# Causal attention with a laid-down order of matmuls, two heads per exponential and shared banks for the narrow rows of maxima

**Profiler page.** How to read it: one execution, slowest core, us unless ns; L and a number is a source line. 1 busy time by engine, 2 the same in 40 slices (tenths; PEclk the granted TensorE clock), 3 DMA queues, 4 the chain that set the end, 5 groups by cost and what they waited for, 6 DMA issues and landing times. The chain is left out here.

```text
span 1027.7 us, 12729 instructions
## 1 busy us (share of the span) xinstructions
PE 824.6 (80%) x4306; PEld 515.1 (50%) x4306; DVE 630.9 (61%) x1272; ACT 413.9 (40%) x852; POOL 196.2 (19%) x352
## 2 busy tenths in 40 slices
PE   2526898898669976899888699766999999838797
PEld 1422333322558853333323579655556666536676
DVE  6787777650865477777742678745327674256575
ACT  4032366667432151466665454244112222124453
POOL 1533111322010021121231000010502222200053
PEclk9856699989879986799988899876999999969899
DMA  7107210000000056300000600089311111030001
GB/s 238 41 9 241 68 57 2 2 2 1 1 1 1 1 175 209 100 26 1 2 1 1 119 1 1 1 285 377 114 47 33 51 42 42 26 129 1 1 1 41
DMA packets 49524, 63.97 MB, mean 62 GB/s; under 512 B 12502, under 2 KB 34774, under 8 KB 49462
## 3 DMA queue, kind: packets, MB, share of 16 engines
q1 hardware_dynamic: 47590, 58.05, 18.3%
q0 software_dynamic: 1872, 5.13, 1.4%
HBM read 50.30 MB, written 15.51 MB: 64 GB/s over the span
## 5 line engine op out<-in xcount | busy, mean ns | idle before, releaser
L731 DVE TENSOR_REDUCE at0mx<-at0ps_s 128x1 f32<-128x128 f32 (+7 forms) x128 | 92.4, 754 | 36.7 <-PE at0ps_s L633 35.9
L731 DVE TENSOR_REDUCE at1mx<-at1ps_s 128x1 f32<-128x128 f32 (+7 forms) x128 | 92.3, 754 | 35.2 <-PE at1ps_s L633 34.1
L707 ACT ACTIVATE at0probs<-at0ps_e 128x512 f32<-128x512 f32 (+3 forms) x192 | 85.0, 493 | 52.7 <-PE at0ps_e L657 51.6
L707 ACT ACTIVATE at1probs<-at1ps_e 128x512 f32<-128x512 f32 (+3 forms) x192 | 84.8, 492 | 53.2 <-PE at1ps_e L657 52.1
L990 PE MATMUL f2ps<-gu_raw,f2xT_b 128*128 x184 | 82.9, 593 | 1.0 <-ACT f2xT_b L1065 1.0
L1083 ACT ACTIVATE f2sg<-f2ps 128x512 f32<-128x512 f32 x31 | 18.5, 598 | 134.1 <-PE f2ps L990 100.9
L632 PE MATMUL at0ps_s<-ks,qs 96*128 96x512 bf16 (+3 forms) x192 | 59.6, 371 | 10.8 <-DVE at0mx L731 6.1
L632 PE MATMUL at1ps_s<-ks,qs 96*128 96x512 bf16 (+3 forms) x192 | 58.9, 368 | 11.6 <-DVE at1mx L731 6.0
L657 PE MATMUL at1ps_e<-qs,ks 99*128 99x512 bf16 (+3 forms) x192 | 58.7, 356 | 3.8 <-ACT at1probs L707 2.1
L657 PE MATMUL at0ps_e<-qs,ks 99*128 99x512 bf16 (+3 forms) x192 | 58.3, 350 | 4.0 <-ACT at0probs L707 2.1
L720 POOL TENSOR_SCALAR_AFFINE_SELECT at1probs<-at1probs 128x128 f32<-128x128 f32 x128 | 36.6, 292 | 127.9 <-ACT at1probs L707 125.9
(11 more groups left out here) (391 smaller groups left out, 1823.1 us busy)
## 6 DMA issues: line engine op xcount, KB each, us to landing
gu_raw<-in_L_ffn_w_gate_up SPq DMA_DIRECT2D x8, 1024.0 KB, 12.7
scratch<-parts SPq DMA_DIRECT2D x8, 768.0 KB, 3.9
qs<-scratch SPq DMA_DIRECT2D x48, 128.0 KB, 2.7
ks<-scratch SPq DMA_DIRECT2D x48, 128.0 KB, 2.8
dn_raw<-in_L_ffn_w_down SPq DMA_DIRECT2D x8, 512.0 KB, 12.1
f2x_in<-slots_in SPq DMA_DIRECT2D x23, 129.0 KB, 2.1
slots_in<-in_c_empty SPq DMA_DIRECT2D x1, 2944.0 KB, 17.2
traw<-in_L_ffn_w_gate_up SPq DMA_DIRECT2D x1, 2048.0 KB, 11.9
```

The source lines that it names most:

```text
L707: act.activation(probs[:, u % NP, 0:n], ps_e[:, u % TB, 0:n], ACT.Exp, scale=HD ** -0.5).then_inc(exp_done, 1)
L731: dve.tensor_reduce(mx[:, p % 2, j, t:t + 1], ps_s[:, i % 2, 0:keys_of(n)], AX.X, ALU.max).then_inc(s_red, 1)
```

**Old kernel.**

- median of three runs: 1035.24 us (1034.73 to 1035.29)
- profiled execution: 1029.49 us, its span 1027.7 us
- TensorE busy: 824.6 us, 80% of the span
- VectorE busy: 630.9 us, 61%
- ScalarE busy: 413.9 us, 40%
- GpSimd busy: 196.2 us, 19%
- granted TensorE clock, mean: 0.882 of full speed

**Task.**

```python
qn = _layernorm(q, ln_g, ln_b)
kn = _layernorm(k, ln_g, ln_b)
scores = jnp.einsum('bhqd,bhkd->bhqk', qn, kn) / jnp.sqrt(jnp.asarray(hd, x.dtype))
causal = jnp.tril(jnp.ones((C, C), bool))
scores = jnp.where(causal, scores, jnp.finfo(scores.dtype).min)
w = jax.nn.softmax(scores, axis=-1)
a = jnp.einsum('bhqk,bhkd->bhqd', w, v)
```

**Change tried.** TensorE's order in the attention stage becomes a list that a small model computes when the program is built: at each step the model takes whichever of the next unit of maxima, the next scores and the next values can start first by its clocks of the engines. The scores of two heads go to two neighbouring banks, and one exponential on ScalarE and one cut on GpSimd serve both. The maxima of the later half of queries are taken as a unit of 512 earlier keys and one of the rest, which VectorE joins with one more operation per phase; units of 128 and 256 keys take four and two heads in one bank with one reduction. The maxima have three banks of 512 in turn, the scores two pairs of banks.

```diff
+STEPS = [(p, kt) for p, (_, qc) in enumerate(PHASES) for kt in range((qc + 1) * TILES)]
+FIRST_STEP = [STEPS.index((p, 0)) for p in range(len(PHASES))]
+PAIR = 2
+PAIRS = len(STEPS) * GH // PAIR
+
+
+def queries_of(s):
+
+    p, kt = STEPS[s]
+    qc = PHASES[p][1]
     lo = max(qc * CH, kt * P)
+    return lo, (qc + 1) * CH - lo, lo == kt * P
...
+def maxima_of(p):
+    work = []
+    for t in range(TILES):
+        if PHASES[p][1] == 1:
+            work += [(p, t, j, 1, 0, CH) for j in range(GH)]
+        width = (t + 1) * P
+        heads = CH // width
+        work += [(p, t, j, heads, PHASES[p][1] * CH, width) for j in range(0, GH, heads)]
+    return work
+MAXIMA = [x for p in range(len(PHASES)) for x in maxima_of(p)]
+MAXIMA_UP_TO = [sum(x[0] <= p for x in MAXIMA) for p in range(len(PHASES))]
+ROW_LAG, MAX_BANKS, SCORE_PAIRS, PROBS = 2, 3, 2, 8
+def with_rows():
+    items = [("max", n) for n in range(len(MAXIMA))]
+    for p in range(len(PHASES)):
+        items.insert(min(MAXIMA_UP_TO[p] + p + ROW_LAG, len(items)), ("rows", p))
+    return items
+ITEMS = with_rows()
+def order_of_products():
+    signal, place, split, late = 0.1, 3.2, 1.15, 1.0e9
+    now = vector = scalar = pool = 0.0
+    free, split_at, placed, exp_at, ready, summed, copied, stood = {}, {}, {}, {}, {}, {}, {}, {}
+    pair = item = step = done = 0
+    rows, order = [], []
+    def advance():
+        nonlocal scalar, pool, done
+        while True:
+            s = done // (GH // PAIR)
+            if rows and rows[0][0] <= done:
+                _, p, i, at = rows.pop(0)
+                scalar = max(scalar, at) + 0.25
+                free[i], placed[p] = scalar + signal, scalar + signal + place
+            elif done in stood and (s < 2 or s - 2 in summed):
+                p = STEPS[s][0]
+                if p > 0 and s == FIRST_STEP[p] + 1 and done % (GH // PAIR) == 1 and p - 1 not in copied:
+                    scalar = copied[p - 1] = max(scalar, summed[FIRST_STEP[p] - 1]) + 0.6
+                scalar = max(scalar, stood[done], summed[s - 2] if s >= 2 else 0) + 0.17 + 0.86e-3 * PAIR * queries_of(s)[1]
+                exp_at[done] = ready[done] = scalar + signal
+                if queries_of(s)[2]:
+                    pool = max(pool, scalar + signal) + 0.41
+                    ready[done] = pool + signal
+                done += 1
+            else:
+                return
+    while pair < PAIRS or item < len(ITEMS) or step < len(STEPS):
+        advance()
+        starts = {}
+        if item < len(ITEMS):
+            starts["max"] = free.get(item - MAX_BANKS, 0 if item < MAX_BANKS else late)
+            if ITEMS[item][0] == "rows":
+                starts["max"] = max(starts["max"], split_at.get(ITEMS[item][1], late))
+        if pair < PAIRS:
+            s = pair // (GH // PAIR)
+            p = STEPS[s][0]
+            starts["scores"] = exp_at.get(pair - SCORE_PAIRS, 0 if pair < SCORE_PAIRS else late)
+            if pair == FIRST_STEP[p] * GH // PAIR:
+                starts["scores"] = max(starts["scores"], placed.get(p, late))
+            if s - step > 2:
+                starts["scores"] = late
+        if step < len(STEPS) and (step + 1) * GH // PAIR <= pair:
+            p = STEPS[step][0]
+            starts["values"] = max(ready.get(step * GH // PAIR + i, late) for i in range(GH // PAIR))
+            if p > 0 and step == FIRST_STEP[p]:
+                starts["values"] = max(starts["values"], copied.get(p - 1, late))
+        kind = min(starts, key=lambda k: max(starts[k], now))
+        assert starts[kind] < late
+        now = max(now, starts[kind])
+        slow = 2 if now < 22 else 1
+        if kind == "scores":
+            now += slow * PAIR * (0.01 + 0.43e-3 * queries_of(pair // (GH // PAIR))[1])
+            stood[pair] = now + 0.22
+            order.append((kind, pair))
+            pair += 1
+        elif kind == "values":
+            now += slow * (0.2 + 1.67e-3 * queries_of(step)[1])
+            summed[step] = now + 0.22 + signal
+            order.append((kind, step))
+            step += 1
+        else:
+            what, n = ITEMS[item]
+            if what == "max":
+                p, t, j, heads, lo, width = MAXIMA[n]
+                now += slow * (0.44e-3 * heads * width + (0.065 * heads if lo == PHASES[p][1] * CH else 0.005))
+                vector = max(vector, now + 0.22) + 0.15 + 1.05e-3 * heads * width
+                free[item] = vector + signal
+                if n + 1 == MAXIMA_UP_TO[p]:
+                    vector += split
+                    split_at[p] = vector + signal
+            else:
+                now += slow * 0.17
+                rows.append((pair, n, item, now + 0.22))
+            order.append(("item", item))
+            item += 1
+    return order
+ORDER = order_of_products()
+MAXIMA_BY = [sum(kind == "max" for kind, _ in ITEMS[:i + 1]) for i in range(len(ITEMS))]
+ROWS_BEFORE = [sum(kind == "scores" for kind, _ in ORDER[:ORDER.index(("item", ITEMS.index(("rows", p))))]) for p in range(len(PHASES))]
...
-        ps_s = pb("ps_s", [P, 2, N])
-        ps_e = pb("ps_e", [P, TB, CH])
+        ps_s = pb("ps_s", [P, MAX_BANKS, CH])
+        ps_e = pb("ps_e", [P, SCORE_PAIRS, PAIR, CH])
...
+            def max_scores(i, n):
+                p, t, j, heads, lo, width = MAXIMA[n]
+                g, qc = PHASES[p]
+                if qc == 0 and (n == 0 or MAXIMA[n - 1][0] < p):
                     pe.wait_ge(m.stacked, (g + 1) * STACK_SIGNALS)
                 free(i)
+                qt, last = qc * TILES + t, lo == qc * CH
+                for h in range(heads):
+                    a = h * width
+                    ins = pe.matmul(ps_s[:, i % MAX_BANKS, a:a + width], qs[0:STK, g, j + h, qt * P:qt * P + P],
+                                    ks[0:STK, g, j + h, lo:lo + width], start=True, stop=not last)
+                    if last:
+                        ins = pe.matmul(ps_s[:, i % MAX_BANKS, a + width - P:a + width], m.above[:], m.identb[:],
+                                        start=False, stop=True)
+                ins.then_inc(s_full, 1)
...
+            def scores(v):
+                s = v // HALF
+                p, kt = STEPS[s]
+                g = PHASES[p][0]
+                if v == FIRST_STEP[p] * HALF:
+                    pe.wait_ge(*rows_place(p))
+                if v >= SCORE_PAIRS:
+                    pe.wait_ge(exp_done, v - SCORE_PAIRS + 1)
+                lo, n, _ = queries_of(s)
+                for i in range(PAIR):
+                    j = v % HALF * PAIR + i
+                    ins = pe.matmul(ps_e[:, v % SCORE_PAIRS, i, 0:n], ks[0:ROWS, g, j, kt * P:kt * P + P],
+                                    qs[0:ROWS, g, j, lo:lo + n], start=True, stop=True)
+                ins.then_inc(st_full, 1)
...
-            for i in ITEMS_FIRST:
-                item(i)
             pe.wait_ge(m.stacked_ones, 16)
-            for u in range(UNITS):
-                scores(u)
-                for i in ITEMS_AFTER[u]:
-                    item(i)
-                if u % GH == GH - 1 and u >= GH:
-                    values(u // GH - 1)
-            values(GROUPS * NST - 1)
+            for kind, n in ORDER:
+                if kind == "scores":
+                    scores(n)
+                elif kind == "values":
+                    values(n)
+                elif ITEMS[n][0] == "max":
+                    max_scores(n, ITEMS[n][1])
+                else:
+                    max_rows(n, ITEMS[n][1])
...
+            for v in range(PAIRS):
+                for p in range(len(PHASES)):
+                    if ROWS_BEFORE[p] == v:
+                        rows_out(p)
+                s = v // HALF
+                n = queries_of(s)[1]
+                if STEPS[s][0] > 0 and v == (FIRST_STEP[STEPS[s][0]] + 1) * HALF + 1:
+                    copy_out(STEPS[s][0] - 1)
+                act.wait_ge(st_full, v + 1)
+                if v % HALF == 0 and s >= 2:
+                    act.wait_ge(pv_done, s - 1)
+                act.activation(probs[:, slots(v), 0:n], ps_e[:, v % SCORE_PAIRS, :, 0:n], ACT.Exp, scale=HD ** -0.5)\
+                   .then_inc(exp_done, 1)
+            copy_out(len(PHASES) - 1)
...
+                pair = probs[:, slots(v), 0:P]
+                pool.affine_select(pair, pair, [[0, PAIR], [1, P]], ALU.is_ge, 0.0, base=0, channel_multiplier=-1)\
+                    .then_inc(masked, 1)
...
+                rows_of = ps_s[:, i % MAX_BANKS, 0:heads * width].rearrange("p (h n) -> p h n", h=heads)
+                dve.tensor_reduce(mx[:, p % 2, lo // CH, j:j + heads, t], rows_of, AX.X, ALU.max).then_inc(s_red, 1)
...
+                if PHASES[p][1] == 0:
+                    c.step(dve.tensor_scalar(nm[:], mx[:, p % 2, 0], -1.0, None, ALU.mult))
+                else:
+                    c.step(dve.tensor_tensor(nm[:], mx[:, p % 2, 0], mx[:, p % 2, 1], ALU.max))
```

(95 more changed lines are left out.)

**Forecast.** The attention stage was taken as bound by TensorE's order of serving VectorE and ScalarE. Groups 13 to 14 us, tail 4 and head 1 or 2 give 19 per attention, 38 for both: 997 us, range 976 to 1018.

**After the run.** Run time went down by 3.8%.

| | before | after |
|---|---|---|
| median | 1035.1 us (1034.73 to 1035.29, 4 runs) | 996.25 us (994.8 to 997.33, 4 runs) |
| ratio to before, 95% interval | | 0.9624 (0.9608 to 0.9641) |
| span of the profiled execution | 1027.7 us | 993.0 us |
| VectorE / ScalarE / GpSimd busy | 630.9 / 413.9 / 196.2 us | 629.3 / 391.1 / 174.7 us |
| granted TensorE clock, mean | 0.882 | 0.899 |

The kernel is 38.9 us faster, and both attentions show it. First the kernel after: the head up to the first exponential of the first attention, the four groups of heads one by one, the whole first attention, the whole second.

A forecast was written before the change was run, and what follows sets the result against it.

The forecast's parts named there:

- No engine's own work fills the stage: First attention: of 161.9 us VectorE is busy 99.3, ScalarE 91.7; the order in which TensorE serves them bounds the stage.
- A group comes down from 35.5 to about 31 us: Steady groups of heads: maxima run ahead by readiness with three banks, VectorE idles less; three groups give 13 to 14 us.
- The tail loses 24 fixed charges of ScalarE, 4 us: Stretch of 30.4 us after the last maxima in the first attention: 24 fixed exponential charges fewer, 4 us saved.
- The head gains 1 or 2 us from fewer, wider units: Head of each attention: fewer, wider units save 1 or 2 us.
- Most of ScalarE's 16.4 us per attention is off the path: Each attention: halving 192 exponentials saves ScalarE 96 x 0.171 = 16.4 us, most of it off the path.
- VectorE gets 4.5 us more: Each attention: 152 reductions instead of 128 and one more operation in four phases add about 4.5 us to VectorE.
- The way to the slower side, TensorE waiting 0.3 us more at each of 192 pairs: Attention stage, two pairs of score banks: waiting for longer exponentials would cost 58 us against 38, ending at 1055 us.

**Why the prediction came out at the time, and which of its steps were wrong.**

The main cause of the gain is TensorE's order. Laid alone on the kernel before, with its old units of maxima and one head per exponential, the order by readiness took it from 1033.0 us, measured beside it, to 1006.0 (ratio 0.9732, 0.9712 to 0.9752). With the old order by count put back into the finished change the kernel took 1020.3 us (ratio 0.9869 against 0.9624): 25 of 39 us were gone. The predicted 997 us was met by 996.25 us, but two of the reasons given for parts of the sum were wrong, and that the sum came so close is in part luck. It put no price on two effects of opposite sign: the sharing of banks by the narrow units, worth 11 to 12 us, and the pairs of heads taken as a whole, which cost about 6 us.

**No engine's own work fills the stage: held.** In the first attention VectorE was busy 99.3 of 161.9 us before and 98.3 of 141.5 after: the same work in less time. Over two steady groups of heads VectorE's waits for TensorE fell from 19.0 us to 6.4; the order alone brought them to 11.8. Of these 12.6 us the two groups became 8.5 us shorter, 3.7 and 4.8; of the rest, 2.6 us went into more of VectorE's work done in these stretches, as the maxima ran further ahead. With the old order in the finished change the two groups took 32.5 us each against 31.0 and 30.0, all at a granted clock of 1.00, so 1.5 and 2.5 us are the order's without any help of the clock. TensorE's records, 32.0 of 34.8 us in a steady group before, did not show that there was room. The Trainium skill, Perfetto Trace Analysis, section Identifying the Most-Contended Engine, says that the busy share of matmuls is no good measure of how near TensorE is to its limit. The trace agrees: the old steady group was 92% covered and still lost 4.8 us with as many products in it (227 records before, 230 after). After the change the records cover 30.1 of 31.0 and 29.5 of 30.0 us; whether TensorE is the limit now was not shown.

**A group comes down from 35.5 to about 31 us: held.** The steady groups measured 34.7 and 34.8 us before, 31.0 and 30.0 after; with the first group, 44.9 to 40.6, three groups gave 12.8 us of the 13 to 14 forecast. Part of it may be the clock, which the prediction left out; the section on the hardware gives an upper bound.

**The tail loses 24 fixed charges of ScalarE, 4 us: right in size, wrong in cause.** From the last group's first exponential to the end it went from 30.4 to 25.7 us. But with one head per exponential in the otherwise finished kernel, all 48 charges of the group in place, it was 26.0 us at the same granted clock, 0.93. With the order alone it was 26.6 us, at a clock of 1.00, against 0.89 before. And with the charges saved but the old order by count it was 30.2 us, at a clock of 0.83. So the saved charges were neither needed nor enough; the tail shortened with TensorE's order and its clock, which were not separated there.

**The head gains 1 or 2 us from fewer, wider units: mis-sized and wrong in cause.** It gained 2.9 us, 17.1 to 14.2. With one head per bank again, as many units in the first phase as before, the head was still 14.25 us; with the order alone and two tiles of 1024 columns it was 17.0. Nor is it the order or the pairs: with the old order in the finished change the head was 14.2 us, with one head per exponential 13.8. What is left of the change are the three banks and the cut of the later queries' units at 512 columns, and every kernel that has them brings the first phase's rows of maxima out earlier (after the change the copy starts at 101.4 us instead of 102.7, from a start 1.9 us later). Which of these two does it was not separated, and neither was the clock: it was 0.62 over the head in the kernels with the three banks, 0.50 in the two without.

**Most of ScalarE's 16.4 us per attention is off the path: held, but the 16.4 us are mis-sized.** That figure adds up fixed charges read from single records. ScalarE's busy time fell by 11.5 us in the first attention, and the pairs by themselves are about 6 us of it, because one-head exponentials that follow each other without a wait overlap: four in a row took 2.06 us, the same columns in two pairs 1.94. Cutting each pair's exponential in two, with all waits and the order left alone, added 6.0 and 5.7 us of busy time and cost about 4 us. The pairs as a whole made the kernel slower: with one head per exponential and the order laid down for single heads it took 988.3 us (ratio 0.9563 against 0.9624). With the order of the pairs and one head per exponential it took 996.65 us. So the loss sits in the order that the model lays for pairs. Why that order is worse is argued, not shown: scores come two heads at a time, and whatever else was ready stands behind both. Inside one order the pairs were a draw: about 4 us saved in charges, about 4 us lost by handing over two banks and two heads at once, both sizes rough.

**VectorE gets 4.5 us more: not seen as busy time.** The reductions do add up to more, 128 of 754 ns before and 152 of 656 ns after, 96.5 and 99.7 us. But the time that they cover fell from 92.4 to 90.5 us, because reductions that need not wait overlap in their records: 4.1 us of overlap before, 9.2 after. The sharing of banks, of which the prediction said little, was worth 11 to 12 us: with one head per bank in the narrow units the kernel took 1007.2 us, for 4.7 and 4.2 us more of VectorE's time in the two attentions. There the rows of maxima came too late: after the first group ScalarE stood three times for 4.7 to 5.1 us before the first scores of a phase.

**The way to the slower side, TensorE waiting 0.3 us more at each of 192 pairs: did not come.** The score matmuls and their weight loads waited for the exponentials 33.3 + 2.1 us in the first attention before, and 17.8 + 4.8 us after.

**What to carry to other kernels.**

When three engines hand work around and none is full, look in the stage for the engine that waits on the one that serves it, and change the order of service first: here that alone was 28 us of 39, with no instruction made cheaper. Saving fixed charges on an engine that waits anyway buys little, and a charge read from single records can overstate what is saved where instructions follow each other without a wait: about 6 us per attention instead of 16.4 here. Merging two instructions can cost more than it saves where the order has to move larger blocks; try the merge and the order apart. Letting narrow work share a buffer was worth 11 to 12 us for 8.9 us of VectorE's time here; that each buffer then holds more work for the engine behind it is the likely reason, not a shown one.

**What the runs showed of the hardware that was not expected.**

TensorE's clock was higher after the change too. In the kernel before, each steady group had a dip, the first one at 0.50 from 157.8 to 160.8 us. The second, in stretches from 190 us on; each line has the window, its length, the busy time and count of TensorE, its weight loads, VectorE, ScalarE and GpSimd, then the granted clock, the share of the DMA engines and GB/s:

```profile
190.00:191.00 1.00, 0.09 (x1) 0.10 (x1) 0.89 (x5) 0.45 (x1) 0.59 (x2) 1.00 0.00 0
191.00:192.00 1.00, 1.00 (x8) 0.53 (x8) 0.45 (x2) 0.84 (x3) 0.00 (x0) 0.81 0.00 0
192.00:193.00 1.00, 1.00 (x7) 0.27 (x9) 0.56 (x2) 0.67 (x2) 0.56 (x2) 0.50 0.01 3
193.00:194.00 1.00, 1.00 (x8) 0.00 (x0) 0.00 (x0) 0.00 (x0) 0.02 (x1) 0.50 0.01 3
194.00:195.00 1.00, 1.00 (x9) 0.57 (x6) 0.01 (x1) 0.33 (x1) 0.00 (x0) 0.50 0.01 3
195.00:196.00 1.00, 0.97 (x8) 0.53 (x7) 0.94 (x3) 0.76 (x4) 0.64 (x3) 0.99 0.01 3
```

The timeline of TensorE around it, start and duration in us; the products of line 671 are values of four heads over 512 queries:

```profile
180.59 1.07 PE L671 MATMUL at0ps_v<-at0probs,v_all 128*32 128x512 f32 x8
182.84 1.07 PE L671 MATMUL at0ps_v<-at0probs,v_all 128*32 128x512 f32 x8
...
190.91 0.22 PE L640 MATMUL at0ps_s<-identb,at0mst 128*48 128x128 bf16 x1 [0.99 <-DVE at0mx L731]
...
192.37 1.94 PE L671 MATMUL at0ps_v<-at0probs,v_all 128*32 128x512 f32 x8
```

TensorE stood for VectorE at the turn of the maxima, busy 0.09 us of the one from 190 to 191, and soon after ran over 3 us at half the clock, 1.2 instead of 2.4 GHz: the same values took 1.94 instead of 1.07 us. That the one brought the other about is not shown. The Trainium skill, TensorE: Matmul & The Clock Gate, section Part 1: The HAM clock gate, names two states, half and full rate. The trace agrees: whole stretches stand at 0.50 or 1.00. The steady groups have a mean of 0.95 before, which is a tenth of 34.7 us at half rate; dense work loses half of that time, so an estimate of at most 1.7 us of the 3.7 and 4.8 us gained per group is the clock's. After the change both groups stand at 1.00, and so they do with the order alone (152.96 to 214.61 us). It is not the order alone that does it: with the old order in the finished change the two groups stood at 1.00 as well, and with one head per bank of maxima, under the new order, a stretch from 179.21 to 212.73 us stood at 0.95. Over the whole first attention the same estimate, from means of 0.87 over 161.9 us and 0.92 over 141.5, gives the clock at most 10 of the 20.4 us gained. How much it really was, was not tried.
